# Mixture stage: pairs summed in PSUM and joined with GpSimd's product, three transposed sums a batch in place of six

**Trace summary.** How to read it: one execution, slowest core, us unless ns; L and a number is a source line. 1 busy time by engine, 2 the same in 40 slices (tenths; PEclk the granted TensorE clock), 3 DMA queues, 4 the chain that set the end, 5 groups by cost and what they waited for, 6 DMA issues and landing times. The chain is left out here.

```text
span 675.5 us, 9766 instructions
## 1 busy us (share of the span) xinstructions
PE 590.9 (87%) x3062; PEld 427.9 (63%) x3062; DVE 497.7 (74%) x1055; ACT 423.4 (63%) x679; POOL 334.4 (50%) x277
## 2 busy tenths in 40 slices
PE   4699899799979898598897999999788878979997
PEld 3577787544545455377685776776576766657774
DVE  5799887579785774878987767867377886847673
ACT  3466555578857773575664788788443337857774
POOL 2355556211020000567567688788332335857886
PEclk9799999679988889999998999999998888979999
DMA  7420333654654404130530000000000000000000
GB/s 247 162 90 37 126 127 94 151 151 88 156 127 95 79 1 148 80 126 7 183 125 2 0 1 1 0 1 1 1 0 1 0 1 0 2 0 16 17 16 16
DMA packets 21587, 41.83 MB, mean 62 GB/s; under 512 B 2896, under 2 KB 7632, under 8 KB 20272
## 3 DMA queue, kind: packets, MB, share of 16 engines
q1 hardware_dynamic: 21536, 41.21, 21.3%
HBM read 33.73 MB, written 7.47 MB: 61 GB/s over the span
## 5 line engine op out<-in xcount | busy, mean ns | idle before, releaser
L483 POOL TENSOR_TENSOR QS<-work,KS 128x512 fp32r<-128x512 f32 x72 | 94.4, 1312 | 124.9 <-ACT KS L571 124.8
L571 ACT ACTIVATE KS<-work 128x512 fp32r<-128x512 f32 x160 | 96.4, 628 | 49.6 <-DVE work L1119 48.8
L561 POOL TENSOR_TENSOR QS<-work,KS 128x512 fp32r<-128x512 f32 x88 | 112.1, 1299 | 29.5 <-ACT KS L571 29.1
L781 ACT ACTIVATE work<-bank,tb_s 128x512 f32<-128x512 f32 x128 | 81.7, 686 | 47.2 <-PE bank L1310 44.1
L1257 DVE SCALAR_TENSOR_TENSOR work<-bank,limit_s,work 128x512 f32<-128x512 f32 x128 | 89.6, 742 | 2.2 <-PE bank L1633 1.9
L1214 DVE TENSOR_SCALAR dec<-bank,tb_s 128x512 bf16<-128x512 f32 x64 | 48.0, 749 | 56.6 <-PE bank L1310 56.0
L725 ACT ACTIVATE work<-bank 128x1024 f32<-128x1024 f32 x64 | 77.8, 1247 | 17.6 <-PE bank L1508 11.4
L1308 PE MATMUL bank<-xhi,up_hi 128*128 128x512 f32 x144 | 61.8, 429 | 6.8 <-DVE work L1115 4.6
L1308 PE MATMUL bank<-xhi,tin_s 128*128 128x512 f32 x128 | 64.4, 503 | 0.0
L443 POOL TENSOR_TENSOR rstd<-veps,mhalf 128x4 f32<-128x4 f32 x24 | 28.9, 1205 | 71.5 <-DVE veps L880 71.5
L1149 DVE SCALAR_TENSOR_TENSOR work<-work,caps_s 128x256 f32<-128x256 f32 x64 | 45.3, 709 | 23.1 <-ACT work L725 22.7
(11 more groups left out here) (154 smaller groups left out, 1362.0 us busy)
## 6 DMA issues: line engine op xcount, KB each, us to landing
tin_s<-g_rows SPq DMA_DIRECT2D x32, 512.0 KB, 5.8
QS<-q_rows SPq DMA_DIRECT2D x14, 192.0 KB
KS<-k_rows SPq DMA_DIRECT2D x14, 192.0 KB
q_rows<-mix_w SPq DMA_DIRECT2D x8, 256.0 KB, 2.9
k_rows<-mix_w SPq DMA_DIRECT2D x8, 256.0 KB, 2.3
QS<-q_rows SPq DMA_DIRECT2D x18, 96.0 KB
KS<-k_rows SPq DMA_DIRECT2D x18, 96.0 KB
X<-in_x SPq DMA_DIRECT2D x4, 256.0 KB, 5.7
```

What stands on the lines that cost most here:

```text
L483: nc.gpsimd.tensor_tensor(node_lo[j % LAG], h_s[:, j % 4, :], node_hi[j % LAG].bitcast(F32), ALU.subtract).then_inc(s["h_lo"], 1)
L561: nc.gpsimd.tensor_tensor(node_lo[j % NODES], h_s[:, j % 4, :], node_hi[j % NODES].bitcast(F32), ALU.subtract).then_inc(s["h_lo"], 1)
L571: return nc.scalar.activation(dst, src, ACT.Copy, **kw)
L781: nc.scalar.activation(act_s[:, j % 4, :], bank[:, j % 4, :], ACT.Silu, bias=tb[:, i:i + 1]).then_inc(s["silu"], 1)
```

**Starting point.**

| what | value |
|---|---|
| median of 3 runs | 678.47 us |
| the profiled execution's own time, span | 677.41 us, 675.5 us |
| busy over the span: TensorE, VectorE, ScalarE, GpSimd | 590.9, 497.7, 423.4, 334.4 us |
| busy from 515 to 530 us (in the mixture phase): TensorE, VectorE, ScalarE, GpSimd | 12.15, 12.03, 6.08, 5.23 us |
| busy from 545 to 560 us (its end): TensorE, VectorE, ScalarE, GpSimd | 10.90, 11.20, 4.70, 4.61 us |
| granted TensorE clock in these two stretches | 0.89, 0.77 |
| GpSimd's product of 128x512 (L541), 12 of them | 1.306 us each |
| VectorE's scaling of the mixture's output by four tiles (L928) | 1.10 us a batch |

**Reference program.**

```python
x = x + 0.5 * _L1_ffn_ref(_layernorm(x), W_in, b_in, W_out)      # tree0
x = x + _L1_attn_ref(_layernorm(x), gate_W, value_W, gamma, beta) # mix
x = x + 0.5 * _L1_ffn_ref(_layernorm(x), W_in, b_in, W_out)      # tree1

def _L1_attn_ref(x, gate_W, value_W, gamma, beta):
    SHIFTS = (-32, -16, -4, -1, 1, 4, 16, 32)
    v = einsum('bld,ed->ble', x, value_W)
    stacked = stack([v] + [roll(v, -s, axis=1) for s in SHIFTS], axis=2)
    gates = sigmoid(einsum('bld,ed->ble', x, gate_W)).reshape(B, L, 9, D)
    out = sum(stacked * gates, axis=2)
    mu, var = mean(out, -1), mean(square(out - mu), -1)
    return (out - mu) * rsqrt(var + 1e-05) * gamma + beta
```

**Modification.** VectorE's products of gates 0, 3 and 6 and the sum of each pair are written over the gate in its PSUM bank, and a new addition joins each pair with GpSimd's product into SBUF, so that TensorE turns three sums a batch. Gates go round four banks, the sums have two banks in turn, and the padded value buffer has a copy for odd and one for even batches, with the value matmuls and the copy moved into the batch before. The scaling of X for the next phase and of the mixture's output moves from VectorE to ScalarE, which takes scale and shift from GpSimd; beta is added to X by GpSimd. The mixture has statistics tiles of its own. The first gates of the phase no longer wait for the last output of the tree phase, whose last two output groups now stand between them, and the last sum of the phase is turned behind the first logits of the next phase, where the related steps stand one to four trees later.

```diff
+        gate_p = rows(0, 3)
...
-        vpad = v_aug[:].rearrange("p t h e -> p (t h e)")[:, 0:L + 2 * PADV]
+        vpads = [v_aug[:].rearrange("p t h e -> p (t h e)")[:, i * (L + 2 * PADV):(i + 1) * (L + 2 * PADV)] for i in range(2)]
...
+        SUMS = 3
+
+        def sum_bank(b):
+            return (psR, psG)[b % 2]
...
-                    def mixture_rstd(b):
-                        if b == 0:
-                            return
-                        pool.wait_ge(S["mix"]["l_eps"], b)
-                        nc.gpsimd.tensor_tensor(rstd[:], veps[:], mhalf[:], ALU.pow).then_inc(S["mix"]["l_rstd"], 1)
+                    def mixture_rstd(lb):
+                        m = S["mix"]
+                        pool.wait_ge(m["l_eps"], lb + 1)
+                        pool.wait_ge(y_ps, NB * PHASES.index("mix") + lb)
+                        nc.gpsimd.tensor_tensor(m_rstd[:], m_veps[:], mhalf[:], ALU.pow).then_inc(m["l_rstd"], 1)
+                        pool.wait_ge(m["l_rstd"], lb + 1)
+                        nc.gpsimd.tensor_tensor(m_shift[:], m_nmean[:], m_rstd[:], ALU.mult).then_inc(m["l_shift"], 1)
 
                     def body(b, last, renorm):
 
-                        pool.wait_ge(s["v_wrap"], b + 1)
-                        for i, g in enumerate((2, 5, 8)):
-                            if i == 1:
-                                mixture_rstd(b)
+                        def gate_product(i):
+                            g = 3 * i + 2
                             pool.wait_ge(s["gate"], 9 * b + g + 1)
-                            pool.wait_ge(s["summed"], at_least(6 * b + 2 * i - 4))
+                            pool.wait_ge(s["v_wrap"], b + 1)
+                            pool.wait_ge(s["pair_v"], at_least(3 * b - 2 + i))
                             sh = PADV + SHIFTS[g]
-                            nc.gpsimd.tensor_tensor(prod_p[:, i, :], act_s[:, g % 3, :], vpad[:, sh:sh + L], ALU.mult).then_inc(s["prod_p"], 1)
-                        if renorm:
-                            rstd_of(NB * (p + 1) + b - 1)
+                            nc.gpsimd.tensor_tensor(prod_p[:, i, :], gate_p[:, i, :], vpads[b % 2][:, sh:sh + L], ALU.mult).then_inc(s["prod_p"], 1)
+
+                        if b:
+                            rstd_of(n0 + b - 2)
+                            shift_of(n0 + b - 2)
+                        gate_product(0)
+
+                        pool.wait_ge(ln_xn, NB * p + b + 1)
+                        nc.gpsimd.tensor_tensor(X[:, TT * b:TT * (b + 1), :], X[:, TT * b:TT * (b + 1), :],
+                                                gb[:, 1, :].unsqueeze(1).to_broadcast([P, TT, P]), ALU.add).then_inc(s["beta"], 1)
+                        if b:
+                            mixture_rstd(b - 1)
+                        gate_product(1)
+                        gate_product(2)
...
+            def mixture_scaled(lb):
+                act.wait_ge(S["mix"]["l_shift"], lb + 1)
+                act.wait_ge(x_new, NB * PHASES.index("mix") + lb)
+                for c in range(TT):
+                    i = nc.scalar.activation(ln2[:, c, :], yT[:, c * P:(c + 1) * P], ACT.Identity,
+                                             scale=m_rstd[:, c:c + 1], bias=m_shift[:, c:c + 1])
+                i.then_inc(y_ps, 1)
...
                         first = b == 0
-                        if first:
-                            tail_copy(p, b)
-                        act.wait_ge(s["v_ps"], b + 1)
-                        act.wait_ge(s["prod_v"], 6 * b)
-                        act.wait_ge(s["prod_p"], 3 * b)
-                        copy(vpad[:, PADV:PADV + L], bank[:, psO, :]).then_inc(s["v_sb"], 1)
-                        act.wait_ge(s["v_sb"], b + 1)
-                        copy(vpad[:, 0:PADV], vpad[:, L:L + PADV])
-                        copy(vpad[:, L + PADV:], vpad[:, PADV:2 * PADV]).then_inc(s["v_wrap"], 1)
+
+                        def value_copy(vb):
+
+                            v, bk = vpads[vb % 2], psO if vb else psR
+                            act.wait_ge(s["v_ps"], vb + 1)
+                            act.wait_ge(s["prod_v"], at_least(6 * (vb - 1)))
+                            act.wait_ge(s["prod_p"], at_least(3 * (vb - 1)))
+                            copy(v[:, PADV:PADV + L], bank[:, bk, :]).then_inc(s["v_sb"], 1)
+                            act.wait_ge(s["v_sb"], vb + 1)
+                            copy(v[:, 0:PADV], v[:, L:L + PADV])
+                            copy(v[:, L + PADV:], v[:, PADV:2 * PADV]).then_inc(s["v_wrap"], 1)
+
                         for g in range(9):
-                            act.wait_ge(s["gate_ps"], 9 * b + g + 1)
-                            if g >= 3:
-
-                                if g % 3 == 2:
-                                    act.wait_ge(s["prod_p"], 3 * b + (g - 3) // 3 + 1)
-                                else:
-                                    act.wait_ge(s["prod_v"], 6 * b + 2 * ((g - 3) // 3) + (g - 3) % 3 + 1)
-                            else:
-                                act.wait_ge(s["prod_p"], 3 * b)
-                                act.wait_ge(s["prod_v"], 6 * b)
-                            nc.scalar.activation(act_s[:, g % 3, :], bank[:, g % 3, :], ACT.Sigmoid).then_inc(s["gate"], 1)
-                            if g == 2 and not first:
+                            j = 9 * b + g
+                            act.wait_ge(s["gate_ps"], j + 1)
+                            g_ps, i = bank[:, j % 4, :], g // 3
+
+                            if g % 3 == 2:
+                                act.wait_ge(s["prod_p"], at_least(3 * (b - 1) + i + 1))
+                            nc.scalar.activation(gate_p[:, i, :] if g % 3 == 2 else g_ps, g_ps, ACT.Sigmoid).then_inc(s["gate"], 1)
+                            if first and g == 1:
+                                value_copy(0)
                                 tail_copy(p, b)
-                            if g == 3 and not first:
-                                x_high(n0 + b - 2, before_of(b + NB - 1))
+                            if not first and g == 3:
+                                tail_copy(p, b)
+                                normalised(n0 + b - 2, before_of(b - 1))
+                            if g == 5 and not last:
+                                value_copy(b + 1)
+                            if not first and g == 6:
+                                mixture_scaled(b - 1)
+                            if not first and g == 7:
+                                x_high(n0 + b - 2, before_of(b - 1))
                     over_batches(p, body)
-
-                    act.wait_ge(s["prod_v"], 6 * NB)
-                    act.wait_ge(s["prod_p"], 3 * NB)
+                    act.wait_ge(s["prod_p"], 3 * NB - 1)
...
-                        for i, g in enumerate((0, 1, 3, 4, 6, 7)):
-                            j = 6 * b + i
-                            dve.wait_ge(s["gate"], 9 * b + g + 1)
+                        if first:
+
+                            dve.wait_ge(S["tree0"]["h_lo"], NCH * NB)
+                            dve.wait_ge(S["tree0"]["h_hi"], NCH * NB)
+
+                        def product(g):
+                            j, i = 9 * b + g, g // 3
+                            dve.wait_ge(s["gate"], j + 1)
                             sh = PADV + SHIFTS[g]
-                            k = i // 2
-                            if i % 2 == 0:
-                                dve.wait_ge(s["summed"], at_least(6 * b + 2 * k - 5))
-                            dst = prod_v[:, k, :] if i % 2 == 0 else prod_v2[:, k % 2, :]
-                            V.tensor_tensor(dst, act_s[:, g % 3, :], vpad[:, sh:sh + L], ALU.mult).then_inc(s["prod_v"], 1)
-                            if i % 2:
-                                dve.wait_ge(s["prod_v"], 6 * b + i + 1)
-                                V.tensor_tensor(prod_v[:, k, :], prod_v[:, k, :], dst, ALU.add).then_inc(s["pair_v"], 1)
-                            if i == 2:
-                                tail_stats(p, b)
-                            if i == 4:
-                                tail_norm(p, b)
-                                tail_add(p, b, False)
-                            if i == 0 and not first:
-                                normalised(n0 + b - 2, before_of(b + NB - 1))
-                            if i == 3 and not first:
-                                x_low(n0 + b - 2, before_of(b + NB - 1))
-                        normalise(n0 + b - 1, before_of(b))
+                            g_ps = bank[:, j % 4, :]
+
+                            V.tensor_tensor(prod_v2[:, i % 2, :] if g % 3 else g_ps, g_ps, vpads[b % 2][:, sh:sh + L], ALU.mult).then_inc(s["prod_v"], 1)
+
+                        def pair(i):
+
+                            g_ps = bank[:, (9 * b + 3 * i) % 4, :]
+                            dve.wait_ge(s["prod_v"], 6 * b + 2 * i + 2)
```

(169 more changed lines are left out.)

95 lines of the change are left out of this document (27 added, 68 removed).

**Effect.** New time over old: 0.9849, so faster.

The changed kernel took 668.23 us (median of 4 runs, 668.14 to 670.09) beside 678.85 us before (median of 4, 676.63 to 681.36): ratio 0.9849, 95% interval 0.981 to 0.9888, so 1.1 to 1.9% faster. The profiled execution took 668.14 us.

A forecast was written before the change was run, and what follows sets the result against it. No single engine was taken to bound the mixture phase; a chain replaces its seams. Three batches at 16.5 us, first 14, handover 3 make 66.5 against 80.7; with about 2 us returned, 678.5 - 12.5 = 666 us, range 656 to 676.

The forecast's parts named there:

- No single engine bounds the phase: Mixture phase, 80.7 us: neither TensorE nor VectorE is busy throughout; the value-copy seams (3.69 us idle) and final drain go.
- VectorE loses 1.6 us a batch: Mixture batch: VectorE drops beta (1.66 us) and two 1.1 us scalings, gains three additions of at most 0.76 us.
- Three turned sums fewer save up to 3.8 us of TensorE a batch, partly hidden: Mixture phase: half of the turned sums, 30.5 us over four batches, leave TensorE, about 3.8 us a batch.
- The replacement is a chain: Mixture rounds: gate, sigmoid, GpSimd's product, addition, freed bank; about 4.5 us, some 6.5 with a power; 17 to 19 a batch.
- 16.5 us a batch: Mixture phase: length taken for three batches; the full chain gave 17 to 19 us, VectorE alone about 13.4.
- The low bound: Mixture batch: VectorE alone would allow about 13.4 us, from 15.0 of 18.7 us less 1.6.
- First batch 14, handover 3 us: Mixture phase: first batch taken at 14 us and the handover to the next phase at 3 us.
- The next phase's first batch gives back 2 us: Next tree phase: first batch gets about 2 us back from GpSimd's second power and the late normalisation.
- Net: 14.2 less 2 forecast: Whole kernel: mixture phase from 80.7 to 66.5 us, about 2 us returned next phase; the sum took 12.5 off.
- The other side, at 682 us: Mixture phase: GpSimd's power and product set every round, batches 20.5 us, phase 81.5; any slower result had chance 0.06.

**Why the prediction was right, and where its steps were off.**

The prediction was 666 us with a range of 656 to 676, and 668.23 us were measured. Direction and size were right; two terms were off, one by 2.5 us too short and one by 2 us too long, and that they partly cancelled is luck.

The main cause of the gain: waits between the batches and at the end of the phase went, as the batches now overlap, VectorE's block between them is lighter, and the next phase's first logits no longer stand behind the last sum. The stretch from ScalarE's last scaling of X in the tree phase ahead to the first activation of the next tree phase went from 89.7 to 78.6 us. With VectorE's scalings and beta put back for three batches, those batches took 7.5 us more, and the kernel 674.56 us (ratio 0.993 to the kernel before, where the changed kernel has 0.9849). With one value buffer again they took 3.8 us more, and the kernel 671.82 us (ratio 0.9913, an interval that just overlaps the changed kernel's). With the last sum turned ahead of the next logits again, the handover took 2.5 us more, and the kernel 672.18 us (ratio 0.9894, not clear of the changed kernel). These parts lie on the same chain, so they need not add up to the gain of 11.1 us, though they are of its size.

Part of these differences is TensorE's granted clock, for which the prediction had no term. In the kernel with the last sum turned ahead of the next logits, batches that this edit doesn't touch took 18.4, 18.0 and 17.0 us at 0.89, 0.91 and 1.00. The batches with one value buffer ran at 0.91, and were 1.9 us longer for the three than the changed kernel's batch at 0.90, of 18.0 us. Those with VectorE's work put back ran at 0.88, 0.83 and 0.83, and were 4.4 us longer for the three than 18.4 us each. How much of the lower clock came from the edits and how much by chance is open.

The third and fourth batches of the kernel before took 18.2 and 17.9 us at 0.91 and 0.89, and the changed kernel's second took 18.0 us at 0.90. So in the middle of the phase, at a like clock, the joined sums took back what the overlap gave: with the gate's bank free at the pair a batch took 16.8 us at 0.90. What the change gained there is in its third and fourth batches, of 17.0 us at 1.00. The larger parts are the second batch (21.2 to 18.0 us, at 0.92 and 0.90) and the handover (6.8 to 3.2 us), where a wait and a clock of 0.54 went together. No run undid the products and pair sums in PSUM, the fourth bank or the earlier first gates by themselves, so their shares are open.

- **"No single engine bounds the phase", and seams and drain are what go.** Right. TensorE was busy 15.0 and VectorE 15.07 of 18 us, yet at each of the last two seams ScalarE stood idle 3.7 to 3.8 us for the product of gate 7.
- **VectorE loses 1.6 us a batch.** Mis-sized: its busy time fell from 15.1 to 12.6 us, 2.5 us. The pair sums, now with an operand in PSUM, took 0.696 us each in place of 0.937, which the prediction didn't count. Beta's 1.66 us was the price beside GpSimd's product; put back into VectorE in the changed kernel, it took 0.69.
- **Three turned sums fewer save up to 3.8 us of TensorE a batch, partly hidden.** The work went (30.5 to 12.8 us over the phase), but none of it was gain. Joining alone in the kernel before gave 678.56 us beside 677.07, ratio 1.0007. Undone in the changed kernel, with six turned sums, it gave 656.96 us, ratio 0.9721 to the kernel before: joining as the change does it made the kernel some 9 us slower than the rest of the change alone (8.5 us in the stretch). The sum of the prediction didn't count this term as gain, but it didn't see that it was a loss either.
- **The replacement is a chain: gate, sigmoid, GpSimd's product behind a power, joined sum, freed bank.** Right, and it is the loss just named. TensorE waited 22.1 us for joined sums. With the same three sums, but the gate's bank free at the pair, the kernel took 657.64 us and the stretch 71.0 us. So the loss is the held bank, and not the number of sums.
- **16.5 us a batch, taken between 13.4 for VectorE alone and 17 to 19 for the whole chain.** Mis-sized: 18.0, 17.0 and 17.0 us were measured, 2.5 us more for the three. The low bound never bore on it; VectorE was busy 12.6 us of 17. A chain that passes through every engine in each round should have been taken at its own length. Its rounds (from one joined sum to the next) were forecast as two of 6.5 and one of 4.5 us, 17.5 together, and were 6.2, 6.1 and 4.7; the 16.5 us taken lay below the forecast's own rounds.
- **First batch 14, handover 3 us.** Near: with the start of the phase set 9.0 us behind that last scaling of X, as before, the first batch took 14.4 us to its last joined sum, and the handover 3.2. That batch ran at a granted clock of 1.00; in the kernel with one value buffer it took 1.4 us longer at 0.93, so the clock may have helped.
- **The next phase's first batch gives back 2 us.** Wrong. From the first activation to the end it took 115.5 us beside 115.9, and 113.4 to 116.6 us over all the kernels. A cost of 2 us there would not stand out of that spread, but none was seen.
- **Net: 14.2 less 2 forecast, 11.1 and 0.4 more measured in the trace**, and 10.6 between the medians. The forecast's terms give 12.2 us, where it took 12.5 off.
- **The other side, at 682 us, with batches of 20.5 us.** It didn't come; the longest was 18.0 us. It was nearest where VectorE's relief was undone, with 20.2 us a batch.

**What to carry to other kernels.**

An addition that merges two producers before the buffer is given back puts the slower producer into the buffer's turnaround; write the partial result elsewhere, give the buffer back, and merge later. Before work is taken off an engine, look at what ends its waits: here TensorE had the room to turn six sums (656.96 us) as well as three (657.64 us), and only the held bank cost time (668.23 us). A median over the whole change hides such a part; undo each part by itself once, since a change that is faster can hold a piece that is slower. Before batches of two traces are compared, compare their granted clocks.

**What the runs showed of the hardware.**

The same 128x512 addition on VectorE took 0.691 us on the mean with one operand in PSUM (the changed kernel), and 0.968 us with both in SBUF (the kernel with the bank given back at the pair). Nine of those twelve took 0.68 to 0.94 us, and three took 1.74. Each of these three began just behind the start of GpSimd's addition of beta to X. One of them:

```profile
511.74 1.26 POOL L559 TENSOR_TENSOR X<-X,gb_s 128x512 f32<-128x512 f32 x1
```

```profile
511.81 1.74 DVE L1310 TENSOR_TENSOR work<-work 128x512 f32<-128x512 f32 x1 [0.43 <-POOL work L551]
```

The kernel before paid the same in its pair sums, which read SBUF alone; from PSUM they took 0.696 us:

```profile
L1282 DVE TENSOR_TENSOR work<-work 128x512 f32<-128x512 f32 x12 | 11.2, 937 | 0.4
```

Which VectorE instruction pays depends on what stands beside GpSimd's. In the kernel before GpSimd's last product of a batch ran beside VectorE's addition of beta, which took 1.66 us, and the scaling of four SBUF tiles took 1.10. With joining alone the product ran beside the scaling, which took 2.06 us, and the addition took 0.69. The page "GPSIMD Engine Reference" of the Trainium skill, in its section on key points, states that GpSimd shares its SBUF interfaces with VectorE and that VectorE instructions with two SBUF inputs, or in a mode that uses two ports, contend with it. The additions agree; in which mode the scaling ran, with one SBUF input, no run here shows.

GpSimd's product of 128x512 took 1.213 us and VectorE's 0.697. The same page and section of the Trainium skill puts VectorE at about twice GpSimd's speed for elementwise work; at 1.7 times, this trace roughly agrees.

A power of only 128x4 elements took 1.01 us on GpSimd in the changed kernel's mixture phase (1.2 us on the mean over the whole kernel before), and the product of the same size behind it 0.20 us. In a chain of 17 us with two of them they are 2 us.

At the drain the granted clock was low. In the kernel before, 4.10 us of idle preceded the last turned sums, and the clock was 0.57 of full speed from 552 to 560 us, close to the lower of its two levels (1.2 and 2.4 GHz). The timeline of that kernel:

```profile
553.53 3.78 PE L1694 MATMUL bank<-ident_s,work 128*128 128x128 f32 x16 [4.10 <-DVE work L1282]
556.96 0.77 PE L1308 MATMUL bank<-xhi,tin_s 128*128 128x512 f32 x1
```

Sixteen matmuls of a turn took 3.78 us there and 1.95 us in the kernel with six sums, which had a granted clock of 1.00 from 480 to 538 us. This drain thus cost twice: the wait, and the slower work behind it.

A wait alone doesn't foretell the clock. In the changed kernel two waits of 2.40 us stood before the same gate matmuls. Behind the one in the second batch the matmuls took 0.63 us, behind the one in the third 0.40, and no fall followed a wait of 2.99 us in the fourth:

```profile
508.81 0.73 PE L1356 MATMUL bank<-xhi,mix_w 128*128 128x512 f32 x1 [2.40 <-DVE work L1310]
509.34 0.63 PE L1357 MATMUL bank<-xlo,mix_w 128*128 128x512 f32 x1
```

```profile
526.75 0.51 PE L1356 MATMUL bank<-xhi,mix_w 128*128 128x512 f32 x1 [2.40 <-DVE work L1310]
527.09 0.40 PE L1357 MATMUL bank<-xlo,mix_w 128*128 128x512 f32 x1
```
